# Recommendation tower on one core: ScalarE alone empties the first two units, look-ups take the high halves first, weight splits stand among comparisons

## The chip, the core and the metric

The kernel runs on one core of one Trainium2 chip. The time is the device time of one execution, in microseconds (us). Five engines work side by side, each in its own order, and wait for each other by semaphores: TensorE (PE in the profile), VectorE (DVE), ScalarE (ACT), GpSimd (POOL) and SyncE (SP), which here only issues transfers. Look-ups and products land in PSUM and are copied from there to SBUF by ScalarE or VectorE.

## What is computed

```python
# 2048 examples, 27 tables of width 128
e = stack([tbl_f[ids[:, f]] for f in range(27)], axis=1)      # (2048, 27, 128)
z = einsum('bnd,bmd->bnm', e, e)[:, i, j]                      # i, j: the 351 pairs above the diagonal
h = concatenate([z, dense_ctx], axis=1)                        # 351 + 16 = 367
h = maximum(h @ W_top1 + b_top1, 0)                            # 367 x 512
h = maximum(h @ W_top2 + b_top2, 0)                            # 512 x 256
y = h @ W_top3                                                 # 256 x 1
```

## The kernel before

**Tiling.** The 2048 examples are 8 pairs of two tiles of 128 (A and B); a pair is handled as 256 columns. Ten of the tables are small (8 or 10 chunks of 128 rows) and stay in SBUF; from the other 17 GpSimd gathers the rows, 34 indirect transfers in each pair (`indirect_dma_start`, L230), with room for one pair in `rows`.

**Small tables.** A table arrives in one of four `stage` buffers. ScalarE rounds it to `table_h` (`high_table`), VectorE subtracts to get the rest, `table_l` (`split_table`). A look-up of table k (`look_up`, L243) multiplies each chunk, high and low half in turn, by a one-hot matrix that VectorE makes from the ids (`compare`, L482, 128x2048 or 128x2560). There are two one-hot buffers, so comparison k waits for look-up k-2. Two tables share a PSUM bank (`look_up_even`, `look_up_odd`), and ScalarE (`copy_small`) carries them to `emb`.

**Gathered tables.** TensorE turns four gathered blocks at a time (`transpose`), ScalarE copies the bank to `emb` (`copy_tile(tile, block, pair)`, five for each tile). There are three such banks, `ps_t`; `TURN_BANK` says which copy must be over before a bank is written again. The even look-up of tables 0 and 1 of the next pair uses the bank of B1, the second block of tile B.

**Products.** `multiply(u, g)` makes the 27x27 products of 64 examples, one unit, with 64 small matmuls; a pair has four units. A unit leaves PSUM by 16 copies of 27 x 112 or 27 x 96 elements (`copy_blocks`, L131), shared between ScalarE and VectorE: half each for units 0 and 1. They go to `inter`, of which the parts that no copy reaches must be zero. `split_high` and `split_low` make its two halves `inter_h` and `inter_l`.

**Layers.** The weights of the first layer arrive in seven pieces, `stage_w1(j)`, in buffers that the layers use later, and are split like the tables, by ScalarE (`high_weights`) and VectorE (`split_weights`). Pieces 5 and 6 reuse the room of 0 and 1, and SyncE loads them when those two are split. `layer1` needs all of them.

**Order.** Every engine's order is written out by hand: a prologue does pair 0 and begins pair 1, then the loop body `pair(g)` runs for pairs 1 to 6, once more for 7, and a tail ends the last units and layers. The prologue's rows are the lines after the helpers: L332 to L356 on TensorE, L442 to L473 on ScalarE, L551 to L587 on VectorE. `inter` lies in the same memory as `stage`, so VectorE clears it (L574) once all tables are split, among its comparisons.

## Time and profile before

| what | value |
|---|---|
| median of 3 runs | 398.66 us (397.25 to 398.94) |
| the profiled execution | 398.65 us, its span 396.7 us |
| TensorE busy | 343.7 us, 87% |
| VectorE busy | 293.0 us, 74% |
| ScalarE busy | 191.0 us, 48% |
| GpSimd busy | 264.0 us, 67% |
| mean granted TensorE clock | 0.966 of full |

The span is the time from the first to the last instruction; some 2 us of the execution lie outside it. All times of the trace are counted from the span's start. The prologue ends, and the loop begins, with the multiplication of unit 2 of pair 0 at 70.28 us; a turn of the loop takes 42.8 us (its first transpose starts at 125.11, 167.99 and 210.71 us). The view of granted clock gives the share of full speed that TensorE got in a stretch: 0.5 and 1.0 are its two levels, 1.2 and 2.4 GHz.

### The profile page before, as it was taken

To read this page: it belongs to the slowest core of one execution; us is meant where nothing else is said; L and a number is where in the kernel's file an instruction comes from. 1 tells how busy PE (TensorE), PEld (TensorE's weight loads), DVE (VectorE), ACT (ScalarE), POOL (GpSimd) and SP (SyncE) were. 2 spreads that over 40 slices of the span, in tenths; PEclk is the share of its full clock that TensorE was granted. 3 is DMA by queue.
4 is the path that set the end of the run, shared out by engine and by line. 5 is a ranking of instruction groups with operands and counts; after the bars stand their busy time and mean duration, and the time that the engine had idled before them with its cause. 6 is when DMAs were issued, how large, how long until landed. Compare 5 with 4: busy or idle time off the path is not lost.

```text
span 396.7 us, 14609 instructions
## 1 busy us (share of the span) xinstructions
PE 343.7 (87%) x6288; PEld 323.8 (82%) x6288; DVE 293.0 (74%) x378; ACT 191.0 (48%) x515; POOL 264.0 (67%) x280
## 2 busy tenths in 40 slices
PE   0765676799899999999999999999999999999566
PEld 0764666699789998899889988999889988998465
DVE  4798788677688787977698679878797769773521
ACT  2345157453358327552566425833665156544740
POOL 6787777777777777777777777777777777710000
PEclk9999796899999999999999999999999999999869
DMA  5989149533323432333333332244234333200000
GB/s 177 279 254 323 48 114 157 125 87 85 96 58 77 109 90 69 77 93 85 87 80 77 94 97 57 75 105 91 66 79 96 85 87 80 71 18 2 6 0 2
DMA packets 24233, 37.24 MB, mean 94 GB/s; under 512 B 6672, under 2 KB 17552, under 8 KB 24208
## 3 DMA queue, kind: packets, MB, share of 16 engines
q0 software_dynamic: 8704, 17.84, 19.0%
q1 hardware_dynamic: 15360, 18.92, 17.9%
q8 instruction: 19, 0.31, 0.3%
q10 hardware_dynamic: 144, 0.12, 0.1%
q14 instruction: 6, 0.05, 0.0%
HBM read 36.85 MB, written 0.01 MB: 93 GB/s over the span
## 4 chain that ended last, share of the span: by engine, by line
PE 75%; DVE 10%; ACT 5%; DMA 4%; issue 4%; SPq 0%; DVEq 0%; ACTq 0%
PE ps_t L247 36%; PE ps_h L286 14%; PE ps_g L272 12%; DVE onehot L488 9%; PE ps_h L294 7%; PE ps_t L262 6%; DMA stage<-small 4%; ACT inter L136 2%; ACT emb L379 1%; DVE table_l L496 1%; DMA hid<-w 1%; ACT table_h L401 1%; ACT w_sb L405 0%; ACT inter_h L392 0%; SPq L163 0%
## 5 line engine op out<-in xcount | busy, mean ns | idle before, releaser
L230 POOL DMA_INDIRECT rows<-tbl,ids_sb x272 | 263.1, 967 | 84.0 <-issue 80.8
L488 DVE TENSOR_TENSOR onehot<-ids_wide,ps_rows 128x2048 fp32r<-128x2048 int32 (+1 forms) x80 | 190.0, 2390 | 41.9 <-PE ps_t L247 37.7
L247 PE MATMUL ps_t<-onehot,table_h 128*128 128x256 f32 x672 | 176.9, 299 | 28.1 <-DVE table_l L496 13.9
L247 PE MATMUL ps_t<-onehot,table_l 128*128 128x256 f32 x672 | 170.7, 290 | 0.0
L247 PEld LDWEIGHTS ps_t<-onehot,table_h 128*128 128x128 f32 x672 | 133.5, 199 | 32.3 <-issue 22.0
L247 PEld LDWEIGHTS ps_t<-onehot,table_l 128*128 128x128 f32 x672 | 133.9, 199 | 0.0
L136 ACT COPY inter<-ps_g 27x112 f32<-27x112 f32 x320 | 77.0, 241 | 44.1 <-PE ps_g L272 39.6
L136 DVE COPY inter<-ps_g 27x112 f32<-27x112 f32 x192 | 50.1, 261 | 27.3 <-PE ps_g L272 25.1
L272 PE MATMUL ps_g<-emb 128*27 128x27 f32 x4096 | 53.3, 195 | 15.4 <-issue 6.1
L272 PEld LDWEIGHTS ps_g<-emb 128*27 128x27 f32 x4096 | 44.6, 106 | 25.7 <-issue 20.9
L372 ACT COPY emb<-ps_t 128x512 f32<-128x512 f32 x33 | 27.8, 841 | 63.6 <-PE ps_t L247 63.5
L379 ACT COPY emb<-ps_t 128x512 f32<-128x512 f32 (+1 forms) x80 | 44.2, 556 | 19.1 <-PE ps_t L262 18.7
L262 PE MATMUL ps_t<-ident,rows 128*128 128x128 f32 x272 | 43.2, 277 | 1.8 <-ACT emb L379 1.8
L396 ACT ACTIVATE hid<-ps_h,b_sb 128x256 f32<-128x256 f32 x32 | 15.2, 474 | 48.9 <-PE ps_h L286 48.9
L286 PE MATMUL ps_h<-inter_h,w_sb 128*128 128x256 f32 x224 | 34.0, 293 | 4.3 <-ACT inter_h L392 4.3
L262 PEld LDWEIGHTS ps_t<-ident,rows 128*128 128x128 f32 x272 | 32.2, 142 | 3.7 <-issue 2.0
L286 PEld LDWEIGHTS ps_h<-inter_h,w_sb 128*128 128x128 f32 x224 | 30.3, 198 | 4.4 <-issue 4.4
L286 PE MATMUL ps_h<-inter_l,w_sb 128*128 128x256 f32 x224 | 32.7, 286 | 0.0
L294 PE MATMUL ps_h<-w_sb,hid 128*128 128x256 f32 x128 | 30.9, 386 | 0.6 <-ACT hid L396 0.6
L518 DVE TENSOR_TENSOR inter_l<-inter,inter_h 128x448 fp32r<-128x448 f32 x32 | 19.9, 623 | 14.5 <-ACT inter_h L392 14.2
L286 PEld LDWEIGHTS ps_h<-inter_l,w_sb 128*128 128x128 f32 x224 | 29.8, 193 | 0.0
L294 PEld LDWEIGHTS ps_h<-w_sb,hid 128*128 128x128 f32 x128 | 23.1, 190 | 3.5 <-ACT hid L396 0.8
(22 smaller groups left out, 75.4 us busy)
## 6 DMA issues: line engine op xcount, KB each, us to landing
ids_wide<-ids_small SPq DMA_DIRECT2D x80, 128.0 KB
rows<-tbl,ids_sb POOLq DMA_INDIRECT x272, 2.8
stage<-small SPq DMA_DIRECT2D x8, 512.0 KB, 9.4
stage<-small SPq DMA_DIRECT2D x2, 640.0 KB, 8.5
hid<-w SPq DMA_DIRECT2D x5, 256.0 KB, 8.6
w_sb<-w SPq DMA_DIRECT2D x2, 256.0 KB, 8.9
w_sb<-w SPq DMA_DIRECT2D x1, 512.0 KB, 4.1
inter<-dense_ctx SPq DMA_DIRECT2D x8, 32.0 KB, 1.8
```

What stands on the lines that cost most here:

```text
L136: last = copy(inter[QUAD * q:QUAD * q + FEATURES, 0:n, b:b + SETS], ps_g[u % 2][QUAD * j:QUAD * j + FEATURES, :, q * SLOT:q * SLOT + n] .r ...
L230: nc.gpsimd.indirect_dma_start(rows[:, s, i, :], None, large_tables[i], bass.IndirectOffsetOnAxis(ap=ids_sb[:, t * LARGE + i:t * LARGE + i ...
L247: last = nc.tensor.matmul(to, part[:, CHUNK_AT[k] + c, :], onehot[:, k % 2, c, :], start=(c == 0 and part is table_h), stop=(c == TABLE_CH ...
L262: last = nc.tensor.transpose(bank[:, i * P:(i + 1) * P], rows[:, s, 4 * k + i, :], ident[:, :])
L272: last = nc.tensor.matmul(ps_g[u % 2][QUAD * j:QUAD * j + FEATURES, c, 0:FEATURES], one, one, start=True, stop=True)
L286: last = nc.tensor.matmul(ps_h[c % 2][:, 0:WIDE], w1_sb[:, j, c * P:(c + 1) * P], part[:, j, :], start=(j == 0 and part is inter_h), stop= ...
L294: last = nc.tensor.matmul(ps_h[s][:, 0:HID2], hid1[:, j, s * P:(s + 1) * P], w2_sb[:, j, :], start=(j == 0), stop=(j == H_CHUNKS - 1))
L372: nc.scalar.copy(emb[:, :, LARGE + k:LARGE + k + 2], ps_t[TURN_BANK[f"S{k}"]][:, :].rearrange("p (f b) -> p b f", f=2)).then_inc(turn_out ...
L379: nc.scalar.copy(emb[:, s * P:(s + 1) * P, 4 * k:4 * k + n], ps_t[TURN_BANK["AB"[s] + str(k)]][:, 0:n * P].rearrange("p (f b) -> p b f", f ...
L396: nc.scalar.activation(hid1[:, c, :], ps_h[c % 2][:, 0:WIDE], ACT.Relu, bias=b1_sb[:, c:c + 1]).then_inc(layer1_out, 1)
L488: nc.vector.tensor_tensor(onehot[:, k % 2, 0:n, :], ids_wide[:, k % IDS, :].unsqueeze(1).to_broadcast([P, n, WIDE]), ps_rows[:, first:firs ...
L518: nc.vector.tensor_tensor(inter_l[:, :, unit_of(u)], inter[:, :, unit_of(u)], inter_h[:, :, unit_of(u)].bitcast(fp32), ALU.subtract).then_ ...
```

## The change

**VectorE.** The clearing of `inter` and the copies of units 0 and 1 of pair 0 are gone from its prologue. The split of table 2 stands before comparison 2. The seven splits of the weights, which stood in a row behind comparison 1 of pair 1, are spread among comparisons 0 to 3 of pair 1.

**ScalarE.** It copies a tensor of zeros, which GpSimd makes, over `inter`, before `copy_small(8, 0)`; it carries all 16 blocks of units 0 and 1; weight pieces 5 and 6 are rounded behind the copies of both units, and tile B's blocks 1 and 2 are copied between the units.

**TensorE.** A look-up runs all high halves, then all low halves, in every pair. For pair 0 it waits for `table_high` before the high halves and for `table_split` before the low ones. `transpose(1, 2, 0)` stands before the second multiplication.

**SyncE.** Ids of tables 2 and 3 of pair 1 and the context rows are loaded before weight pieces 5 and 6; `b1`, `b2` and `w3` no longer wait for four weight splits, only `w2` does.

**Waits.** The waits for the weights, which stood once before the loops, stand in `layer1`, `layer2`, `layer1_act` and `score`, so they are in the loop body.

```diff
@@ sync
-            load_ids(0, 1)
-            load_ids(1, 1)
+            for k in range(4):
+                load_ids(k, 1)
+            load_ctx(0)
             for j in range(5, SLOT):
                 sp.wait_ge(w1_split, j - 4)
                 sp.dma_start(stage_w1(j), w1[:, j, :]).then_inc(w1_in[j], 16)
-            load_ctx(0)
-            sp.wait_ge(w1_split, 4)
             sp.dma_start(b1_sb[:, :], b1).then_inc(weights_in, 16)
-            sp.dma_start(w2_sb[:, :, :], w2).then_inc(weights_in, 16)
...
+            sp.wait_ge(w1_split, 4)
+            sp.dma_start(w2_sb[:, :, :], w2).then_inc(weights_in, 16)
@@ gpsimd
+            nc.gpsimd.memset(zero[:, :], 0.0).then_inc(zero_made, 1)
@@ tensor
             def look_up(k, to, g):
                 pe.wait_ge(onehot_ready, g * SMALL + (k + 1))
-                for c in range(TABLE_CHUNKS[k]):
-                    for part in (table_h, table_l):
+                for part in (table_h, table_l):
+                    if isinstance(g, int) and g == 0:
+                        pe.wait_ge(table_high if part is table_h else table_split, k + 1)
+                    for c in range(TABLE_CHUNKS[k]):
...
             def layer1(c, g):
+                if c == 0:
+                    pe.wait_ge(w1_split, SLOT)
...
             def layer2(s, g):
+                pe.wait_ge(weights_in, 16 * 4)
...
             transpose(1, 1, 0)
+            transpose(1, 2, 0)
             multiply(1, 0)
-            transpose(1, 2, 0)
...
-            pe.wait_ge(w1_split, SLOT)
-            pe.wait_ge(weights_in, 16 * 4)
@@ scalar
             def layer1_act(c, g):
+                act.wait_ge(weights_in, 16 * 4)
...
+            act.wait_ge(zero_made, 1)
+            act.wait_ge(table_split, SMALL)
+            nc.scalar.copy(inter[:, :, :].rearrange("p m b -> p (m b)"), zero[:, :].to_broadcast([P, SLOT * WIDE])
+                           ).then_inc(inter_zero, 1)
             copy_small(8, 0)
             copy_tile(0, 4, 0)
+            act.wait_ge(sides_in, 16)
+            for j in range(5):
+                high_weights(j)
             act.wait_ge(inter_zero, 1)
-            act.wait_ge(sides_in, 16)
-            for j in range(SLOT):
-                high_weights(j)
-            tile_b(0)
-            act.wait_ge(weights_in, 16 * 4)
+            copy_tile(1, 0, 0)
+            unit(0, 0, range(QUADS))
+            copy_tile(1, 1, 0)
+            copy_tile(1, 2, 0)
+            split_high(0, 0)
+            unit(1, 0, range(QUADS))
+            split_high(1, 0)
+            high_weights(5)
+            copy_tile(1, 3, 0)
+            high_weights(6)
+            copy_tile(1, 4, 0)
@@ vector
             def score(s, g):
+                dve.wait_ge(weights_in, 16 * 4)
...
-            dve.sem_inc(unit_out_dve, 2)
+            dve.sem_inc(unit_out_dve, 2 + UNITS // 2)
...
             split_table(1)
+            split_table(2)
             compare(2, 0)
-            split_table(2)
             compare(3, 0)
...
-            dve.wait_ge(table_split, SMALL)
-            nc.vector.memset(inter[:, :, :], 0.0).then_inc(inter_zero, 1)
             compare(8, 0)
             compare(9, 0)
             compare(0, 1)
+            split_weights(0)
+            split_weights(1)
+            split_weights(2)
             compare(1, 1)
-            for j in range(SLOT):
-                split_weights(j)
-            unit(0, 0)
+            split_weights(3)
+            split_weights(4)
             split_low(0, 0)
-            unit(1, 0)
             compare(2, 1)
+            split_low(1, 0)
+            split_weights(5)
             compare(3, 1)
-            split_low(1, 0)
-            dve.wait_ge(weights_in, 16 * 4)
+            split_weights(6)
```

What stands in a row on VectorE in the prologue, from its first comparisons (`onehot`) over the table splits (`table_l`) to the copies of the units (`inter<-ps_g`). Before:

```order
L488 TENSOR_TENSOR onehot<-ids_wide,ps_rows 128x2048 x2
L496 TENSOR_TENSOR table_l<-stage,table_h 128x1024 x2
L488 TENSOR_TENSOR onehot<-ids_wide,ps_rows 128x2048
L496 TENSOR_TENSOR table_l<-stage,table_h 128x1024
L488 TENSOR_TENSOR onehot<-ids_wide,ps_rows 128x2048
...
L496 TENSOR_TENSOR table_l<-stage,table_h 128x1280
L574 MEMSET inter 128x1792
L488 TENSOR_TENSOR onehot<-ids_wide,ps_rows 128x2560 x2
L488 TENSOR_TENSOR onehot<-ids_wide,ps_rows 128x2048 x2
L501 SCALAR_TENSOR_TENSOR w_sb<-hid,sides,w_sb 128x512 x2
```

And of the changed kernel:

```order
L508 TENSOR_TENSOR onehot<-ids_wide,ps_rows 128x2048 x2
L516 TENSOR_TENSOR table_l<-stage,table_h 128x1024 x3
L508 TENSOR_TENSOR onehot<-ids_wide,ps_rows 128x2048 x2
...
L516 TENSOR_TENSOR table_l<-stage,table_h 128x1280
L508 TENSOR_TENSOR onehot<-ids_wide,ps_rows 128x2560 x2
L508 TENSOR_TENSOR onehot<-ids_wide,ps_rows 128x2048
L521 SCALAR_TENSOR_TENSOR w_sb<-hid,sides,w_sb 128x512 x2
```

The third split has moved ahead of comparison 2, and comparison 8 follows the last table split with no clearing between.

What stands in a row on ScalarE from the copy of tables 6 and 7 to the copy of tile B's block 1. `emb` copies of 128x256x2 are `copy_small`, those of 128x128 are `copy_tile`. Before:

```order
L372 COPY emb<-ps_t 128x256x2
L379 COPY emb<-ps_t 128x128x4
L372 COPY emb<-ps_t 128x256x2
L379 COPY emb<-ps_t 128x128
L405 ACTIVATE w_sb<-hid,sides 128x512 x2
L405 ACTIVATE w_sb<-w_sb,sides 128x512 x2
L405 ACTIVATE w_sb<-hid,sides 128x512 x3
L379 COPY emb<-ps_t 128x128x4
...
L379 COPY emb<-ps_t 128x128x4
L392 CAST inter_h<-inter 128x7x64
```

And of the changed kernel:

```order
L376 COPY emb<-ps_t 128x256x2
L383 COPY emb<-ps_t 128x128x4
L475 COPY inter<-zero 128x1792
L376 COPY emb<-ps_t 128x256x2
L383 COPY emb<-ps_t 128x128
L412 ACTIVATE w_sb<-hid,sides 128x512 x2
L412 ACTIVATE w_sb<-w_sb,sides 128x512 x2
L412 ACTIVATE w_sb<-hid,sides 128x512
L383 COPY emb<-ps_t 128x128x4
...
L383 COPY emb<-ps_t 128x128x4 x2
L398 CAST inter_h<-inter 128x7x64
```

The zeros now stand ahead of the copy of tables 8 and 9, two of the seven weight pieces have left the row ahead of tile B, and the copies of tile B's blocks 1 and 2 stand together. Behind the last row shown stand unit 1, its split, and the two weight pieces.

## Rows read from the trace of the kernel before

**Rows 1.** The page: TensorE's busy time, and the chain that ended last, by engine

```profile
PE 343.7 (87%) x6288; PEld 323.8 (82%) x6288; DVE 293.0 (74%) x378; ACT 191.0 (48%) x515; POOL 264.0 (67%) x280
...
PE 75%; DVE 10%; ACT 5%; DMA 4%; issue 4%; SPq 0%; DVEq 0%; ACTq 0%
```

**Rows 2.** Chain of waits from 8 to 80 us, in order: start, us, what

```profile
25.12 8.11 DMA stage<-small
...
33.26 1.27 ACT table_h L401
...
36.04 2.27 DVE onehot L488
...
40.15 0.51 DVE inter L574
...
41.62 2.77 DVE onehot L488
...
44.53 7.70 PE ps_t L247 x40
...
55.31 2.95 DMA hid<-w
...
58.28 1.39 ACT w_sb L405 x2
...
62.84 3.78 PE ps_t L247 x16
...
69.65 0.39 ACT emb L379
...
70.28 1.05 PE ps_g L272 x67
71.33 1.97 issue
```

**Rows 3.** Timeline of VectorE: start, us, engine, line, operation, count, idle before

```profile
9.77 2.54 DVE L496 TENSOR_TENSOR table_l<-stage,table_h 128x1024 fp32r<-128x1024 f32 x2
14.95 2.29 DVE L488 TENSOR_TENSOR onehot<-ids_wide,ps_rows 128x2048 fp32r<-128x2048 int32 x1 [2.65 <-PE ps_t L247]
17.20 1.23 DVE L496 TENSOR_TENSOR table_l<-stage,table_h 128x1024 fp32r<-128x1024 f32 x1
...
40.15 1.55 DVE L574 MEMSET inter<- 128x1792 f32 x1 [0.44 <-DVE table_l L496]
...
60.38 2.18 DVE L136 COPY inter<-ps_g 27x112 f32<-27x112 f32 x8
```

**Rows 4.** Timeline of ScalarE, same columns

```profile
16.12 1.05 ACT L401 CAST table_h<-stage 128x1024 fp32r<-128x1024 f32 x1 [5.08 <-DMA stage<-small]
...
52.91 1.33 ACT L405 ACTIVATE w_sb<-hid,sides 128x512 fp32r<-128x512 f32 x2
...
60.17 2.01 ACT L136 COPY inter<-ps_g 27x112 f32<-27x112 f32 x8
62.21 0.58 ACT L379 COPY emb<-ps_t 128x512 f32<-128x512 f32 x1
62.69 0.57 ACT L392 CAST inter_h<-inter 128x448 fp32r<-128x448 f32 x1
```

**Rows 5.** Busy time by stretch: PE, PEld, DVE, ACT, POOL, then granted clock

```profile
41.00:44.50 3.50, 0.04 (x1) 0.00 (x0) 3.50 (x3) 1.08 (x2) 2.67 (x3) 0.89 0.23 59
44.50:48.00 3.50, 3.47 (x16) 3.50 (x17) 2.61 (x1) 0.00 (x0) 2.81 (x3) 0.50 0.22 56
```

**Rows 6.** Chain of waits from 118 to 168 us, a turn of the loop

```profile
by line: PE ps_t L247 45.0%; PE ps_g L272 18.8%; PE ps_h L286 13.4%; PE ps_h L294 7.3%; PE ps_t L262 6.9%; DVE onehot L488 5.7%; issue 2.4%; ACT emb L379 0.8%
...
143.84 2.66 PE ps_t L247 x20
```

**Rows 7.** List of waits over the whole span: total us, times, longest

```profile
POOL rows L230 <- PE ps_t L262: 1.8, 6, 0.3
```

More of the change, by code:

```diff
@@ L71, in tower @@
         sides = sb("sides", [P, 2, SLOT])
+        zero = sb("zero", [P, 1])
         row_int = sb("row_int", [P, 8 + 10], int32)
@@ L109, in tower @@
         const_zero = sem("const_zero")
+        zero_made = sem("zero_made")
         const_made = sem("const_made")
@@ L206, in _ @@
                         load_ctx(g)
-                    if k >= 2 or g > 1:
+                    if k >= 4 or g > 1:
                         load_ids(k, g)
@@ L333, in _ @@
             for k in range(0, SMALL, 2):
-                pe.wait_ge(table_split, k + 1)
                 look_up_even(k, 0)
-                pe.wait_ge(table_split, k + 2)
                 look_up_odd(k + 1, 0)
@@ L381, in copy_tile, with unit @@
                                ).then_inc(turn_out, 1)
-            def unit(u, g):
+            def unit(u, g, which=None):
+                if which is None:
+                    which = (2, 3) if u < UNITS // 2 else (1, 2, 3)
                 act.wait_ge(unit_done, g * UNITS + (u + 1))
-                copy_blocks(nc.scalar.copy, u, (2, 3) if u < UNITS // 2 else (1, 2, 3), unit_out_act)
+                copy_blocks(nc.scalar.copy, u, which, unit_out_act)
             def split_high(u, g):
@@ L510, in copy_first, with unit @@
                                       ).then_inc(first_out, 1)
-            def unit(u, g):
+            def unit(u, g, which=None):
+                if which is None:
+                    which = (0, 1) if u < UNITS // 2 else (0,)
                 dve.wait_ge(unit_done, g * UNITS + (u + 1))
-                copy_blocks(nc.vector.tensor_copy, u, (0, 1) if u < UNITS // 2 else (0,), unit_out_dve)
+                copy_blocks(nc.vector.tensor_copy, u, which, unit_out_dve)
             def split_low(u, g):
```

## The prediction

> **What bounds the kernel now.** I read the page first: TensorE is busy for 87% of the span and carries 75% of the chain that ended last [rows 1]. A turn of the loop confirms it: in the chain from 118 to 168 us all but 5.7% (comparisons), 2.4% (issue) and 0.8% (ScalarE) is TensorE's [rows 6]. The change leaves each turn's work alone, so it can win only in the prologue, before the loop's first multiplication at 70.28 us [rows 2]. The second view is therefore the chain from 8 to 80 us [rows 2]. There the end passes from table loads to ScalarE (33.26), VectorE (36.04 to 44.4), TensorE (44.53), then a weight load (55.31), ScalarE (58.28), and TensorE again at 62.84. Timelines of VectorE and ScalarE [rows 3, 4] give the durations and show who waits. The third view is the clock: TensorE was idle for 3.5 us ahead of 44.53, was granted 0.89 of full clock there, and ran at 0.50, its 1.2 GHz level, from 44.5 to 48 [rows 5]. So 40 look-up matmuls took 7.70 us [rows 2] where 20 take 2.66 at 2.4 GHz in the loop [rows 6].
>
> GpSimd's gathers could be a hidden floor under an earlier TensorE. They waited for TensorE 6 times, 1.8 us in all [rows 7], and TensorE's list has no wait for them: they are ahead. I cost them at nothing for a shift of some microseconds.
>
> **Step 1: split 2 ahead of comparison 2.** Before, comparison 2 ran at 14.95, and split 2 at 17.20 [rows 3]. Table 2 lands at 16.12 and its high half takes 1.05, to 17.17 [rows 4]. In the new order VectorE stands idle from 12.3 (9.77 + 2.54, rows 3) to 17.2, then splits (1.2), and comparison 2 starts at 18.4 and ends at 20.65. Comparison 3 ends at 22.85, split 3 at 24.0. High halves first let look-up 0 start at about 9.8, as early as split 0 [rows 3], and finish look-up 1 by 16.6 (two at 3.4); TensorE then has nothing until 20.65. An idle of that length came with the lower clock at 44.5 [rows 5], so I take look-up 2 at 1.2 GHz, 3.4 us (16 matmuls took 3.78 with their first latency at 62.84, rows 2). Comparison 4 must wait for it, to 24.3. Before, it and split 4 (2.2 and 1.2, together 3.4) ended at 25.12, when table 8's load could go [rows 2], so it had started at 21.7. **Delay so far 2.6 us.** SyncE loads table 8 when split 4 is over, now at 27.7. If it takes the same 8.11 us, the high half (1.27) ends at 37.1, split 8 at 38.6 (1.5, split 2's 1.23 scaled from 1024 to 1280 elements), comparison 7 (2.2 from start to start, 14.95 to 17.20 in rows 3) at 40.8, split 9 at 42.25.
>
> **Step 2: no clearing on VectorE.** It cost 1.55 us with 0.44 of idle ahead [rows 3]. Comparison 8 can start at 42.25 right behind split 9; before it started at 41.62 [rows 2]. So of the 2.6 lost, 2.0 are won back, **0.6 us later**. The clearing on ScalarE has no row; the nearest are the memset (1.55) and a high half of 1280 elements (1.27 in rows 2), which scaled to 1792 gives 1.8. It stands between copies that end near 44 and look-up 9, which ends near 50, so either end costs nothing; uncovered it would cost 1.8.
>
> **Step 3: clock and look-ups 8 and 9.** Before, TensorE idled 3.5 us ahead of look-up 8. Now look-up 7 runs from 40.8 to 42.8, a transpose group follows, and comparison 8 is ready at 45.0 (2.77, rows 2). Idle 1.8 us, and I take the clock to stay at 2.4 GHz. Look-up 8 then ends at 47.7 (2.66, rows 6), comparison 9 at 47.8, look-up 9 at 50.5. Before it ended at 52.23 (44.53 + 7.70). **1.7 us earlier.** Bounds: if the clock falls all the same, 52.7; if tables land sooner and VectorE is never kept waiting, comparison 8 starts at 40.3, and look-up 9 ends at 48.6.
>
> **Step 4: ScalarE from look-up 9 to tile B's block 1**, whose copy frees the bank for the look-up at 62.84. Before: copies to 52.91, five weight pieces, a wait for piece 5 (loaded at 55.31, landed 2.95 later), pieces 5 and 6 (1.39), tile B0, unit 0 shared with VectorE (2.01 beside 2.18), B1 (0.58) [rows 2 to 4]. Now: copies 0.7, five pieces at 0.67 each (two took 1.33) 3.3, B0 0.58, sixteen unit copies 2 x 2.01 = 4.0, B1 0.6: 9.2 us, to 59.7. Each operation follows some 0.03 to 0.06 sooner than its duration says, so I take 59.5: **3.3 us earlier**. The DMA wait and two pieces (4.1 us) are gone, one half of a unit (2.0) is added. Pieces 5 and 6 cost nothing while they hide behind units.
>
> The Trainium skill speaks against this step: its page "PSUM — Partial Sum Buffer", section Specifications (TRN2), says that ScalarE and VectorE can read PSUM side by side at full bandwidth if their banks differ. The trace agrees that sharing pays. Its page "VectorE: DVE Perf Modes", section The TRN2 errata, gives a ScalarE copy from PSUM 172 cycles plus one for each element, 237 ns for 112; by that figure the two units would be about 0.5 us cheaper, and the sum 395.7.
>
> **Step 5: ScalarE to tile B's block 4**, for which the loop's first multiplication waits. Behind 59.5: B2 0.58, split 0.57, unit 1 4.0, split 0.57, piece 5 0.67, B3 0.58, piece 6 0.67: 7.6, so B4 starts at 67.1, where it started at 69.65 [rows 2]. TensorE's own way there (62.84 to 69.65, 6.8 us) would end at 66.3; ScalarE has become the later by 0.8. VectorE's comparison 3 of pair 1 waits for that look-up and not for ScalarE; split 6 ends near 70, and `layer1` needs it some 10 us later. **2.5 us earlier.**
>
> **Step 6: waits and order in the loop.** Each turn gains three waits on TensorE, four on ScalarE, two on VectorE, for counts long reached. Behind the ones on TensorE queue all its matmuls, and everybody waits for them. The loop already has such register and wait instructions, and all "issue" in its chain is 2.4% of 50 us, 1.2 us [rows 6]. Low bound 0; high bound the 0.24 between the copy at 69.65 and 70.28, on each. I take 0, the end that this row is nearer to: a turn's waits together cost no more than 1.2 us now. High halves first changes no count: 16 weight loads and 16 matmuls as before, nothing. SyncE now has ids 2 and 3 and the context ahead of pieces 5 and 6; they wait for comparison 8 (45.0) at most, before the weight splits at 52; nothing. The second transposition ahead of a multiplication: 0.4 either way, hidden behind ScalarE.
>
> **The sum.** 398.65 (profiled) - 2.5 = 396.15; I say 396.2. The profiled execution stands at the median, 398.66, so nothing is to be shifted.
>
> **Rivals.**
> *Everything better* (0.24). Loads that are issued later find emptier queues and land in less than 8.11 us; each microsecond won moves comparison 8 and all behind it, up to 1.9 us. Also the 1.97 us "issue" in the first multiplication [rows 2] may shrink, with weights loaded earlier. Against: nothing in VectorE's row shows a shorter landing. Time 393.8 to 395.3. The Trainium skill's page "Runtime: NRT & Kernel Launch", section Instruction fetch mechanics, calls the crossing of an instruction block mostly hidden; by that the 1.97 could vanish. The trace does not agree where it stands now.
> *The clock falls anyway, or the delay is larger* (0.22). Look-ups 8 and 9 take 7.70 from 45.0, to 52.7, 2.2 later than in my sum: 398.3, no change. For it: by my own sum TensorE still pauses for about 2 us ahead of look-ups 7 and 8 each, which leaves it little work there.
> *Slower* (0.08). The waits in the loop are not free. At 0.24 each, three on TensorE in seven turns cost 5.0 us: 401.2. It decides from 0.21 each (4.5 us, 2.5 given back and 2 lost). Against: [rows 6].
> *The middle case* (0.46): 396.2, between 395.3 and 397.0.
>
> **How the numbers follow.** A measurement can tell about 0.5% here, 2 us: faster is below 396.67, slower above 400.65. Of the middle case some 0.33 lies below that line; with 0.24 it makes 0.57 faster. Same 0.33: the rest of the middle and most of the clock case. Slower 0.10: the waits and 0.02 of unforeseen loss. The range takes in both cases beside the middle and leaves out the loop's waits and the best end: 393.9 to 398.9.
>
> **What would show it.** Right: VectorE idle from 12.3 to 17.2; comparison 8 starting at 42.3 (40.3 to 43); granted clock 1.0 from 41 to 50; sixteen unit copies in a row on ScalarE; the even look-up of pair 1 at 59.5; the first multiplication of the loop at 67.8; turns of 42.8 us. Wrong: clock at 0.5 behind 45; a turn longer than 42.9 us; TensorE waiting for rows or for weight splits.

## The result, and the profile after

The changed kernel takes **393.16 us** (median of 4 runs, 392.83 to 394.33) where the kernel before took 398.8 beside it (4 runs, 397.25 to 399.15): ratio 0.9871, 95% interval 0.9837 to 0.9905. A second series of ten runs gave 393.72 against 396.88, 0.9928 (0.9881 to 0.9975). Forecast were 396.2 us, a ratio of 0.994, and a range from 393.9. The direction was right. The gain came out over twice as large in the first series (5.6 us for 2.5) and the time below the range; in the second the gain was 3.2 us and the time just below the range, and the interval holds the ratio that was forecast. Of x_clear_on_vector, b_units_act and b_late_entry below, one run of ten was a slow one: it is in their medians and ranges, but not in their ratios.

The page of the changed kernel: busy time, instruction fetches, chain by engine.

```profile
PE 342.4 (88%) x6288; PEld 322.7 (83%) x6288; DVE 286.8 (73%) x361; ACT 195.6 (50%) x532; POOL 265.1 (68%) x281
...
q8 instruction: 18, 0.29, 0.3%
...
PE 72%; DVE 5%; ACT 5%; issue 2%; ACTq 0%; DVEq 0%
```

TensorE has the same 6288 matmuls and the same busy time, less 1.3 us [rows 1]. The chain's shares can't be set beside those of before: they add up to 84%, since the chain of the changed kernel can be followed back only to 57.67 us, and that of before to 0.68. Its first piece:

```profile
57.67 0.01 issue
```

From the loop's entry to the end, which both chains cover, VectorE has 20.7 us in both and ScalarE 12.2; issue fell from 10.9 to 7.7 us, and TensorE's own part rose from 280.7 to 281.8. VectorE's timeline, as in [rows 3]:

```profile
17.45 1.23 DVE L516 TENSOR_TENSOR table_l<-stage,table_h 128x1024 fp32r<-128x1024 f32 x1 [4.48 <-ACT table_h L408]
...
24.63 2.29 DVE L508 TENSOR_TENSOR onehot<-ids_wide,ps_rows 128x2048 fp32r<-128x2048 int32 x1 [0.42 <-PE ps_t L252]
...
36.41 1.49 DVE L516 TENSOR_TENSOR table_l<-stage,table_h 128x1280 fp32r<-128x1280 f32 x1 [0.56 <-ACT table_h L408]
...
41.42 5.55 DVE L508 TENSOR_TENSOR onehot<-ids_wide,ps_rows 128x2560 fp32r<-128x2560 int32 x2
```

VectorE stands idle for 4.48 us ahead of split 2, as forecast, and comparison 4 starts at 24.63 (forecast 24.3). Comparison 8 starts at 41.42: the delay has been made up and 0.2 us more, since no clearing stands before it. SyncE's transfers, with the loads of tables 8 and 9 and of weight pieces 5 and 6:

```profile
28.08 1.47 SPq L170 DMA_DIRECT2D stage<-small  x2
...
51.90 1.55 SPq L199 DMA_DIRECT2D hid<-w  x2
```

ScalarE, as in [rows 4]:

```profile
35.10 1.28 ACT L408 CAST table_h<-stage 128x1280 fp32r<-128x1280 f32 x1
...
44.53 1.70 ACT L475 COPY inter<-zero 128x1792 f32<-128x1792 f32 x1
...
53.90 4.01 ACT L138 COPY inter<-ps_g 27x112 f32<-27x112 f32 x16
57.94 1.07 ACT L383 COPY emb<-ps_t 128x512 f32<-128x512 f32 x2
...
59.36 4.02 ACT L138 COPY inter<-ps_g 27x112 f32<-27x112 f32 x16
...
65.73 0.37 ACT L383 COPY emb<-ps_t 128x128 f32<-128x128 f32 x1
```

Table 8 is rounded at 35.10 with no idle ahead: it landed at most 7.0 us after 28.08, not 8.11 [rows 2]. The clearing takes 1.70 and has idle behind it. Both units are 16 copies in a row, and tile B's last copy starts at 65.73 instead of 69.65. The stretches of [rows 5] after the change:

```profile
41.00:44.50 3.50, 3.14 (x17) 2.77 (x16) 3.50 (x3) 1.33 (x2) 2.89 (x3) 0.53 0.29 81
44.50:48.00 3.50, 3.50 (x28) 3.36 (x29) 3.27 (x2) 1.73 (x2) 2.59 (x4) 0.98 0.35 86
```

The lower clock now falls on look-up 7. Look-ups 8 and 9 run at 2.4 GHz and end at 49.7, where the kernel before ended them at 52.2. TensorE's timeline at the loop's entry:

```profile
58.57 2.08 PE L252 MATMUL ps_t<-onehot,table_h 128*128 128x256 f32 x8 [2.49 <-ACT emb L383]
...
66.36 2.00 PE L277 MATMUL ps_g<-emb 128*27 128x27 f32 x128 [1.78 <-ACT emb L383]
...
71.82 1.84 PE L277 MATMUL ps_g<-emb 128*27 128x27 f32 x128
```

The loop's first multiplication starts at 66.36, 3.9 us sooner than at 70.28, and its 128 matmuls run in one piece, where 1.97 us of issue stood in them [rows 2]. A turn of the loop has not changed (its chain from 112 to 162 us, as in [rows 6]):

```profile
by line: PE ps_t L252 45.1%; PE ps_g L277 18.2%; PE ps_h L293 13.4%; PE ps_t L267 7.5%; PE ps_h L302 7.3%; DVE onehot L508 5.7%; issue 2.3%; ACT emb L383 0.8%
...
137.54 2.66 PE ps_t L252 x20
```

**Where the 5.82 us between the profiled executions (398.65 and 392.83) lie.** Mark in each trace the start of the loop's first multiplication, the same instruction one turn on (117.19 and 111.05) and in the last pair (371.60 and 365.25). Up to the first mark the new kernel wins 3.92 us, in the first turn (46.91 against 44.69) 2.22, in the six turns behind it 0.21, and behind the last mark it loses 0.53. The first turn wins less than the 3.37 us of stalls that are gone. The changed kernel's turn, which has none, ran at 1.2 GHz for 3.4 us, from 68.5 to 71.9. TensorE had been at work since 66.36, behind an idle of 1.78 us, and was busy throughout. The stretch, with the granted clock (0.57) behind the engines' busy times:

```profile
68.00:72.00 4.00, 3.92 (x42) 3.60 (x41) 1.61 (x6) 3.40 (x13) 3.09 (x4) 0.57 0.33 96
```

The profiled execution is the fastest of its four, and not typical in all. In the one profiled in the second series (r_after, 396.01 us) the loop begins at 70.13, no sooner than before, and only the first turn is shorter (44.4).

### The profile page after: what moved, and what is told of

Its sections match the earlier page's. It is cut to its first block, busy times and chain, and to the rows that moved or that the text cites. A ratio compares the mean times of both kernels' runs of the same rounds, so it can differ in the third digit from the quotient of the medians.

```text
span 390.8 us, 14649 instructions
## 1 busy us (share of the span) xinstructions
PE 342.4 (88%) x6288; PEld 322.7 (83%) x6288; DVE 286.8 (73%) x361; ACT 195.6 (50%) x532; POOL 265.1 (68%) x281
## 4 chain that ended last, share of the span: by engine, by line
PE 72%; DVE 5%; ACT 5%; issue 2%; ACTq 0%; DVEq 0%
PE ps_t L252 32%; PE ps_h L293 14%; PE ps_g L277 12%; PE ps_h L302 7%; PE ps_t L267 6%; DVE onehot L508 5%; ACT inter L138 3%; ACT emb L383 1%; ACT inter_h L398 1%; ACT w_sb L412 0%; ACT hid L403 0%; DVE hid L546 0%; DVE hid L549 0%; ACTq L494 0%; DVEq L545 0%
## 5 line engine op out<-in xcount | busy, mean ns | idle before, releaser
L252 PE MATMUL ps_t<-onehot,table_h 128*128 128x256 f32 x672 | 102.1, 297 | 24.9 <-DVE onehot L508 20.0
L252 PEld LDWEIGHTS ps_t<-onehot,table_h 128*128 128x128 f32 x672 | 88.0, 196 | 28.4 <-issue 16.0
L138 ACT COPY inter<-ps_g 27x112 f32<-27x112 f32 x336 | 81.1, 241 | 41.7 <-PE ps_g L277 38.1
L252 PE MATMUL ps_t<-onehot,table_l 128*128 128x256 f32 x672 | 96.9, 290 | 0.0
L252 PEld LDWEIGHTS ps_t<-onehot,table_l 128*128 128x128 f32 x672 | 89.9, 199 | 0.0
L277 PEld LDWEIGHTS ps_g<-emb 128*27 128x27 f32 x4096 | 44.7, 105 | 24.8 <-issue 19.8
L138 DVE COPY inter<-ps_g 27x112 f32<-27x112 f32 (+1 forms) x176 | 45.9, 261 | 23.8 <-PE ps_g L277 21.9
L403 ACT ACTIVATE hid<-ps_h,b_sb 128x256 f32<-128x256 f32 x32 | 15.2, 476 | 49.7 <-PE ps_h L293 49.7
```

The source lines that it names most:

```text
L138: last = copy(inter[QUAD * q:QUAD * q + FEATURES, 0:n, b:b + SETS], ps_g[u % 2][QUAD * j:QUAD * j + FEATURES, :, q * SLOT:q * SLOT + n] .r ...
L252: last = nc.tensor.matmul(to, part[:, CHUNK_AT[k] + c, :], onehot[:, k % 2, c, :], start=(c == 0 and part is table_h), stop=(c == TABLE_CH ...
L277: last = nc.tensor.matmul(ps_g[u % 2][QUAD * j:QUAD * j + FEATURES, c, 0:FEATURES], one, one, start=True, stop=True)
L403: nc.scalar.activation(hid1[:, c, :], ps_h[c % 2][:, 0:WIDE], ACT.Relu, bias=b1_sb[:, c:c + 1]).then_inc(layer1_out, 1)
```

## The experiments

Each kernel ran beside the kernel before on the same chip. The medians of the kernel before lay between 396.9 and 398.8 us, so a difference of less than 2 us between kernels of different series says little. One series held x_share_units, x_clear_on_vector and x_compare2_first; one x_alternate, x_hoist, b_units_act and r_compare2_first; one x_splits_row, x_pieces_ahead, b_clear_on_act and x_cast8_early. "Comparison 8", "entry" (the loop's first multiplication), the first turn's length and the issue stalls over 0.3 us in that turn come from the profiled execution. Rows named r_ repeat the kernel above them.

| kernel | median (range, runs) | ratio, 95% | comp. 8 | entry | 1st turn | stalls |
|---|---|---|---|---|---|---|
| before | 398.8 | 1 | 41.62 | 70.28 | 46.9 | 3.37 |
| changed | 393.16 (392.8 to 394.3, 4) | 0.9871, 0.984 to 0.991 | 41.42 | 66.36 | 44.7 | 0 |
| r_after | 393.72 (391.9 to 397.5, 10) | 0.9928, 0.988 to 0.998 | 43.75 | 70.13 | 44.4 | 1.58 |
| b_clear_on_act | 393.96 (392.5 to 397.1, 8) | 0.9911, 0.987 to 0.995 | 38.81 | 66.24 | 45.0 | 2.02 |
| r_clear_on_act | 393.92 (392.0 to 395.0, 6) | 0.9890, 0.985 to 0.993 | 38.73 | 65.78 | 45.2 | 2.62 |
| x_clear_on_vector | 397.22 (394.8 to 401.8, 10) | 0.9974, 0.994 to 1.001 | 44.09 | 70.21 | 44.3 | 1.43 |
| x_pieces_ahead | 396.70 (393.6 to 398.8, 10) | 0.9951, 0.992 to 0.999 | 41.61 | 69.92 | 46.1 | 1.50 |
| x_share_units | 397.03 (395.5 to 398.6, 10) | 0.9991, 0.997 to 1.001 | 41.61 | 65.62 | 48.8 | 4.31 |
| r_share | 397.52 (1) | | 41.24 | 65.24 | 49.3 | 4.21 |
| b_units_act | 398.16 (395.1 to 401.2, 10) | 0.9988, 0.995 to 1.003 | 40.84 | 68.99 | 44.3 | 0.95 |
| x_hoist | 397.35 (395.8 to 400.7, 10) | 0.9995, 0.996 to 1.003 | 42.97 | 70.53 | 44.7 | 0.81 |
| x_splits_row | 393.11 (392.3 to 395.3, 6) | 0.9888, 0.986 to 0.992 | 41.97 | 66.88 | 42.8 | 0 |
| x_alternate | 393.66 (392.5 to 394.6, 4) | 0.9889, 0.984 to 0.994 | 41.12 | 66.06 | 44.3 | 1.04 |
| x_compare2_first | 391.62 (390.5 to 392.4, 4) | 0.9850, 0.980 to 0.990 | 40.39 | 65.52 | 44.8 | 1.39 |
| r_compare2_first | 391.52 (390.4 to 394.6, 4) | 0.9849, 0.978 to 0.992 | 40.03 | 64.96 | 44.3 | 1.14 |
| x_cast8_early | 390.56 (388.7 to 391.5, 4) | 0.9814, 0.977 to 0.986 | 38.84 | 63.73 | 44.6 | 1.75 |
| r_cast8_early | 389.42 (388.9 to 392.7, 6) | 0.9790, 0.975 to 0.983 | 39.14 | 64.05 | 43.2 | 0 |

### The clearing, taken back and made alone

```diff
@@ x_clear_on_vector, against the changed kernel (the copy of zeros is gone from ScalarE)
             split_table(9)
+            dve.wait_ge(table_split, SMALL)
+            nc.vector.memset(inter[:, :, :], 0.0).then_inc(inter_zero, 1)
@@ b_clear_on_act, against the kernel before (GpSimd makes zero, VectorE's memset is gone)
+            nc.scalar.copy(inter[:, :, :].rearrange("p m b -> p (m b)"), zero[:, :].to_broadcast([P, SLOT * WIDE])
+                           ).then_inc(inter_zero, 1)
             copy_small(8, 0)
```

> The changed kernel with inter cleared by VectorE between split 9 and comparison 8, as before. Step 2 of the prediction: comparison 8 starts 2.0 us later (43.4 against 41.42) and all behind it, so 395.2. Rival: the clock, which fell to 0.50 from 41.2 to 44.6 in the changed kernel, falls at another moment and adds or hides a microsecond: 394 to 396.5. If the clearing had been hidden on VectorE, 393.2.

> The kernel before with one part of the change: inter is cleared by ScalarE ahead of the copy of tables 8 and 9, from a tensor of zeros that GpSimd makes, and not by VectorE. Theory (VectorE feeds the look-ups, and comparison 8 waits for it): comparison 8 starts at about 39.7 us in place of 41.62, look-up 9 ends 1.9 us sooner; but weight piece 5 and the rest of ScalarE's row behind follow, as its load waits for splits which now start sooner by the same: the loop begins about 1.9 us sooner, 396.5 where the kernel before has 398.5. Rival (parts don't work alone, as the units by ScalarE alone did not): 398, no change.

> The kernel before with the clearing of inter moved to ScalarE, once more. Theory (VectorE's row ahead of comparison 8 sets look-ups 8 and 9, and with 1.55 + 0.44 us less of it TensorE idles too shortly for the clock to fall in most executions): comparison 8 at 38.8 to 39.7 us, look-ups 8 and 9 together 5.3 us and not 7.7, ratio 0.990, 394. Rival (the clock is lowered in many executions all the same): 0.995 or more, 396.3.

Taking it back costs 3.5 us against the ten runs of the changed kernel (1.8 by the ratios, whose intervals overlap); alone in the kernel before it gives 4.3 and 4.5 (398.24 and 398.37 beside it). **One part by itself brings as much as the whole change.** That does not make the others worth nothing: in the changed kernel three more of them, taken back, cost some 3 to 4 us each by the medians, and one, taken back, wins 2. The prices of the parts do not add up. VectorE and then the chain of waits of b_clear_on_act:

```profile
38.81 5.55 DVE L495 TENSOR_TENSOR onehot<-ids_wide,ps_rows 128x2560 fp32r<-128x2560 int32 x2
```

```profile
41.77 2.63 PE ps_t L250 x20
...
44.51 2.63 PE ps_t L250 x20
...
50.87 3.40 DMA hid<-w
```

Comparison 8 comes 2.8 us sooner: 2.0 from the clearing and its idle, as step 2 has it, the rest from table 8, which was rounded 0.8 us sooner (32.49). Look-ups 8 and 9 take 5.3 us together and not 7.70 [rows 2]. So 5.1 us are won at the end of look-up 9, and 4.0 of them reach the loop's entry (the wait for piece 5's load has grown to 3.40). The expectation had 1.9 us, since it left out the clock. In x_clear_on_vector the same stretch is back at the low clock:

```profile
47.00:51.00 4.00, 4.00 (x21) 4.00 (x22) 2.58 (x1) 0.00 (x0) 3.03 (x4) 0.57 0.44 90
```

This trace alone would not show it, as r_after's looks the same (comparison 8 at 43.75, entry at 70.13). All 18 traces together do: of the four with the clearing on VectorE, look-ups 8 and 9 took 6.5 to 7.7 us in three and 5.3 in one (b_units_act, where the lower clock fell on look-up 7); of the fourteen with it on ScalarE they took 5.3 in thirteen, and 6.8 in r_after.

### Weight pieces 5 and 6

```diff
@@ x_pieces_ahead, against the changed kernel
-            for j in range(5):
+            for j in range(SLOT):
                 high_weights(j)
...
-            high_weights(5)
             copy_tile(1, 3, 0)
-            high_weights(6)
             copy_tile(1, 4, 0)
```

> The changed kernel, but ScalarE rounds all seven weight pieces in a row ahead of tile B, as the kernel before does. Theory (a chain through ScalarE sets the loop's entry, and pieces 5 and 6 with the wait for piece 5's load were on it): rounding of piece 5 waits until about 55.5 us, both are over at 56.9, the copy of tile B's block 1 ends near 62, the even look-up of pair 1 starts near 62.1 (58.57 in the changed kernel) and the loop's first multiplication near 69.5 (66.36): about 3 us longer than the changed kernel, 396. Rival (the gain comes from the clearing and the clock, ScalarE has slack): the even look-up moves, but the loop's first multiplication by less than 1 us, and the time stays at 393 to 394.

As the theory has it. ScalarE waits for the load again, and all behind it is late by that:

```profile
55.59 1.33 ACT L412 ACTIVATE w_sb<-hid,sides 128x512 fp32r<-128x512 f32 x2 [1.87 <-DMA hid<-w]
56.83 0.56 ACT L383 COPY emb<-ps_t 128x512 f32<-128x512 f32 x1
```

The even look-up of pair 1 starts at 61.96 and the loop at 69.92, 3.6 us after the changed kernel's 66.36 (3.4 with comparison 8 at the same time).

### Who carries the units

```diff
@@ x_share_units and r_share, against the changed kernel, on ScalarE; VectorE gets units 0 and 1 back
-            unit(0, 0, range(QUADS))
+            unit(0, 0)
...
-            unit(1, 0, range(QUADS))
+            unit(1, 0)
```

> The changed kernel with units 0 and 1 of pair 0 shared between ScalarE and VectorE again (8 copies each), VectorE's standing ahead of the two low splits. ScalarE's row gets 4 us shorter: block B1 is copied by about 56.5 instead of 58.5, and the even look-up of pair 1 starts at 56.5. Theory: TensorE's own way to the loop (7 us) then decides, ScalarE is ready earlier, and the instruction stall comes back in its place: the loop's first multiplication starts near 63.5 with a stall of 1.5 to 2 us, gain about 2 us, 391.2. Rival: VectorE's weight splits and comparison 2 and 3 come later by its 4.4 us and eat the gain: 393.2 or more.

> The kernel with shared units (x_share_units) once more, one look. TensorE's program in it is that of the changed kernel word for word, yet its profile had a stall of 3.10 us at 69.99 and one of 1.21 at 104.19. Theory R: another pattern of stalls this time, and a time 1 to 4 us off 396.1. Theory L or any theory by which the kernel sets it: the same two stalls within 0.5 us.

> The kernel before with one part of the change alone: ScalarE carries all 16 blocks of units 0 and 1 of pair 0, VectorE none; the weight pieces stay where they were, all seven ahead of tile B. So far TensorE stalled for instructions at the same matmul of the loop's first multiplication (the 592nd or 593rd of the program) in the four profiles with shared units (1.97, 2.44, 3.10, 2.81 us) and in none of the four where ScalarE alone empties units 0 and 1. Theory U (the stall goes with the sharing): none above 0.5 us here. By the prediction's working ScalarE's row is 4 us longer and the loop is entered 1.5 to 2 us later than before (near 72); with the stall of 2 gone the time is that of the kernel before, within 1 us. Theory T (the stall goes with the moment at which the loop is entered or with something else in the change): the stall stays near 2 us, and the time is 1.5 to 2 us above the kernel before.

This one surprised. With shared units the loop begins **sooner**, at 65.62 and 65.24, as ScalarE is relieved; yet the time is 3.3 to 3.9 us longer. TensorE of x_share_units, and the granted clock there:

```profile
65.62 1.28 PE L277 MATMUL ps_g<-emb 128*27 128x27 f32 x103 [2.57 <-ACT emb L383]
69.99 0.53 PE L277 MATMUL ps_g<-emb 128*27 128x27 f32 x25 [3.10 <-issue]
```

```profile
67.00:71.00 4.00, 1.01 (x27) 0.95 (x28) 2.38 (x4) 0.43 (x2) 3.08 (x4) 0.54 0.38 99
71.00:75.00 4.00, 4.00 (x102) 3.78 (x102) 1.35 (x4) 3.04 (x12) 3.09 (x4) 0.60 0.23 65
```

After 103 of the 128 matmuls TensorE stands for 3.10 us (2.81 in r_share) with nothing to wait for in its program, and comes back at half its clock: the first turn takes 48.8 and 49.3 us. TensorE's own program is the same as in the changed kernel, where nothing stalls there. So in the changed kernel units by ScalarE alone are worth 3 to 4 us, and the traces show them in the first turn: 4.3 us of stalls and 6.8 us at 1.2 GHz (9.9 in r_share), where the changed kernel had none and 3.4. In the kernel before (b_units_act, with VectorE's halves of units 0 and 1 given to ScalarE) they bring nothing measurable: pieces 5 and 6 are still ahead of tile B. Neither theory of its expectation fits: 0.95 us of stall remain, and the entry came at 68.99 and not near 72, in part since look-ups 8 and 9 ran at full clock in this execution.

### The waits for the weights

x_hoist puts the waits of TensorE, ScalarE and VectorE back ahead of the loops.

```diff
@@ tensor
             transpose(1, 4, 0)
+            pe.wait_ge(w1_split, SLOT)
+            pe.wait_ge(weights_in, 16 * 4)
             with pe.Fori(1, PAIRS - 1) as g:
```

> The changed kernel with the waits for the weights once before the loops again, on TensorE, ScalarE and VectorE, instead of in every turn. Step 6 of the prediction takes the waits in the loop at 0: loop turn 42.8 us with and without. TensorE then waits before the loop for the split of weight piece 6 (68.5 us in the changed kernel) instead of entering at 66.4, so 0 to 2.2 us later: 393.2 to 395.5. Rival: the waits in the loop cost 0.1 or more each, then a turn is 0.3 us shorter and the time up to 2 us lower.

Its turns take 42.4 to 42.8 us, those of the changed kernel 42.8: nine waits in each turn cost nothing that can be seen. But hoisted, the wait lies on the path:

```profile
70.53 2.04 PE L277 MATMUL ps_g<-emb 128*27 128x27 f32 x128 [4.44 <-DVE w_sb L520]
```

ScalarE was done at 67.7; TensorE waits for the last weight split, 2.6 us more. The median, 397.35, is 3.6 to 4.2 us above the changed kernel's and beyond what was expected (395.5 at most); in the profiled execution comparison 8 was 1.5 us late as well. The wait in `layer1` is what allows pieces 5 and 6 to be late.

### Orders that cost nothing

x_alternate lets each chunk's high and low half follow each other again; x_splits_row puts weight splits 0 to 4 in a row.

```diff
@@ x_splits_row
-            split_weights(0)
-            split_weights(1)
-            split_weights(2)
             compare(1, 1)
-            split_weights(3)
-            split_weights(4)
+            for j in range(5):
+                split_weights(j)
```

> The changed kernel with high and low half in turn in every look-up again, and in pair 0 one wait for the split table ahead of each, as before. The prediction costs high halves first at nothing in the loop. In the prologue only look-up 0 starts some 1 us later, and VectorE is idle from 12.9 to 17.4 all the same. Expected: loop turn 42.8 us, time within 0.7 us of the changed kernel (393.2 to 393.7 in two series). Rival: high halves first hide a split in later look-ups too; then 1 to 2 us more.

> The changed kernel, but weight splits 0 to 4 stand in a row behind comparison 1 of pair 1, no longer three ahead of it. Theory: comparison 1 of pair 1 is done by 55 us in either order and the look-up that needs it starts at 62, and piece 5 is loaded 0.7 us later but has some 8 us of slack: no change against the changed kernel, 393 to 394. Rival (where the splits stand decides when piece 5 arrives or when VectorE is free): split_low(0), at 59.51 in the changed kernel, and the comparisons 2 and 3 behind it move by the same 0.7 us or more, and the time by 1 us or more.

393.66 and 393.11 us: neither order costs or wins anything that can be measured here. From comparison 8 to the loop's entry both take 24.9 us, as the changed kernel does.

### Split 2, and table 8 sooner

```diff
@@ x_compare2_first, against the changed kernel
-            split_table(2)
             compare(2, 0)
+            split_table(2)
@@ x_cast8_early, on top of it, on ScalarE
+            high_table(8)
             copy_small(4, 0)
             copy_tile(0, 1, 0)
             copy_tile(0, 2, 0)
-            high_table(8)
             high_table(9)
```

> The changed kernel with comparison 2 of pair 0 ahead of the split of table 2 again, as before. Step 1 of the prediction: the swap leaves VectorE idle from 12.9 to 17.4 and costs 2.6 us at comparison 4. Without it comparison 2 runs at about 14, comparison 4 starts at 21.7 or sooner, table 8 is loaded some 3 us earlier, and comparison 8 starts at 39.5 to 40.5 (41.42 in the changed kernel). If all behind it follows, the time is 1 to 2 us below the changed kernel's 393.2, near 391.7. Rival: from comparison 8 on the table loads or the loop's entry decide, and the time stays within 0.5 us of 393.2.

> The changed kernel with comparison 2 ahead of split 2 once more, on the same chip as the other three: the fastest so far, 391.62 us median of 4. Expected 390.5 to 392.5 again, 1 to 2 us below the changed kernel, with comparison 8 starting at 40.4 and no instruction stall in the loop's first multiplication. If its median is within 0.5 us of 393.5, the gain of the first series was chance.

> The version with comparison 2 ahead of split 2, and in addition ScalarE rounds table 8 ahead of the copies for look-up 5 (it stood behind them, and began at 34.07 and 33.69 us in two executions). Theory (each microsecond by which comparison 8 comes sooner shows in the time): table 8 has landed by about 32.5, split 8 starts some 1.2 us sooner, comparison 8 at 39.2 (40.39 before), and the time is about 1 us shorter, 390.6. Rival (the table's landing is the limit, or holding back the copies delays look-ups 6 and 7 by as much as it gives): no change, 391.6, or up to 1 us longer.

> The changed kernel with comparison 2 ahead of split 2 and table 8 rounded ahead of the copies for look-up 5, once more. Theory: 390.6 again, ratio 0.981, comparison 8 at about 38.8 us and the loop's first multiplication at about 63.7. Rival (the first series was lucky by the clock): 391.5, no better than the version with comparison 2 first alone.

The old place of split 2 is worth about 2 us, and the result is faster than the changed kernel. Comparison 4 starts 2.9 us sooner (21.77 for 24.63), of which 1.0 to 1.4 reach comparison 8, as ScalarE's copies for look-up 5 hold back the rounding of table 8 (34.07 and 33.69). Rounding it ahead of them gives another 1 to 2 us by the medians, though the intervals of the ratios overlap. ScalarE and SyncE of x_cast8_early:

```profile
32.51 1.26 ACT L408 CAST table_h<-stage 128x1280 fp32r<-128x1280 f32 x1 [3.46 <-DMA stage<-small]
```

```profile
25.74 1.46 SPq L170 DMA_DIRECT2D stage<-small  x2
```

Here ScalarE does wait for the table, so its landing is seen: 6.8 us after the load was issued. This is the **fastest version**, 390.56 and 389.42 us.

### What settled little

b_late_entry adds seven small ScalarE copies ahead of tile B's last copy in the kernel before, to delay the loop's entry alone. b_pad200 and x_pad200 let TensorE count up a semaphore that nobody reads 200 times ahead of its first look-up, to shift its program.

```diff
@@ x_pad200
+            for _ in range(200):
+                pe.sem_inc(pad, 1)
```

> The kernel before, with seven small ScalarE copies (96 elements into columns of emb that nobody reads, some 0.25 to 0.3 us each, 1.8 to 2.1 in all) ahead of the copy of tile B's block 4 that opens the loop. Nothing else is changed. Theory A (the 1.97 us issue stall in the loop's first multiplication is a delay counted from the loop's entry, so that waiting for ScalarE and waiting for instructions overlap): the first multiplication starts about 1.8 us later, at 72.1, the stall shrinks to 0.2 or less, and the time is that of the kernel before within 0.5 us. Rival B (the stall belongs to the load on the transfer queues at 62 to 73 us, or to the number of instructions run): it stays near 2 us, and the time is 1.8 to 2.1 us longer, about 400.6.

> The changed kernel with 200 increments of a semaphore nobody waits for ahead of TensorE's first look-up, where it idles until 10.3 us; they make about 100 instructions and do no work. They move every later instruction of TensorE by some 100 places against the places where its program is fetched block by block. Theory L: the stall at 54.7 us in the second multiplication (1.29 in the changed kernel) moves some 50 matmuls earlier, and the loop's first two multiplications may get stalls or not; time 393.2 to 397. Theory R: stalls as at random; mean time as r_after within 1 us. A theory of no role for the fetch: 393.2, the same gaps as the changed kernel.

> The kernel before with the same 200 increments ahead of its first look-up, where TensorE idles until 11.1 us. Theory L: its stalls of 1.97 us (at 73.3) and 1.41 us (at 107.2) move or vanish, and the time falls by up to 3.4 us, to 394 to 398.8. Theory R: the time stays within 1 us of the kernel before. If the two stalls vanish here and the time falls by their 3.4 us, the part of the gain that the prediction did not have comes from where the blocks end and not from the change's own work.

b_late_entry: 397.36 us (393.87 to 400.43, 10 runs), 0.9988 (0.9955 to 1.0021). The copies fitted into ScalarE's own idle time, 1.55 us there in the kernel before, so the entry was not delayed (69.25) and the question not put.

The pads were no clean shift either. The increments took long enough for the first look-up to start at 31.8 us in place of 10, and then the first turn took 47.5 and 47.0 us, and **each** from the second to the sixth 49.5 to 52.1: 453.99 us with the change (1.1477, 1.1378 to 1.1576) and 458.32 without (1.1557, 1.1469 to 1.1646). The page and the chain of x_pad200:

```profile
q8 instruction: 64, 1.05, 1.0%
```

```profile
182.15 3.08 issue
```

The changed kernel fetches 18 packets of instructions of this queue, none of them between 107 and 327 us; x_pad200 fetches 64, nine of them between 200 and 250 us, and stalls for them.

## Why the prediction missed

**What bounds the kernel** was right. Turns are the same, and GpSimd is ahead (it waited for TensorE's transposes 11 times, 3.4 us in all, 1.8 in [rows 7]). Nearly all of the gain is in the prologue and in its echo in the first turn.

**Step 1** was right on its mechanism and on the delay at comparison 4. Undone, it gives 2 us. Its last term was too large: table 8 was taken to land after 8.11 us, and took 7.0 at most (6.8 where it is seen). That is 0.8 us at comparison 8, 41.42 for 42.25. No row had shown the shorter landing.

**Step 2** held: 2.0 us at comparison 8, the copy on ScalarE 1.70 (forecast 1.8) and hidden. What the place is worth in the end is 3.5 to 4.4 us, since the clock of look-ups 8 and 9 hangs on it, which step 3 counts.

**Step 3** held in its term: look-ups 8 and 9 at 2.4 GHz, 5.3 us from start to end, finished at 49.7 for 50.5; the 0.8 is step 1's. Its picture did not: a clock of 1.0 from 41 to 50 was to be the sign of it, but the clock was at 0.5 from 41.2 to 44.6, on look-up 7, and back in time. That part was luck. What the step did not say either is that this differs between executions. In r_after ScalarE rounded table 8 only at 37.45, held by look-up 5's copies after a stretch at 1.2 GHz; comparison 8 came at 43.75, and look-ups 8 and 9 took 6.8 us:

```profile
44.50:48.00 3.50, 2.88 (x14) 2.51 (x13) 3.50 (x2) 2.77 (x3) 2.59 (x4) 0.50 0.22 61
```

That execution took 396.01 us. The rival "the clock falls anyway" is thus real, in one traced execution of two. Ten runs spread over 5.6 us, and their mean granted clock goes with it: the four at 0.951 to 0.961 took 395.1 to 397.5 us, the six at 0.965 to 0.974 took 391.9 to 393.8. Where in them the clock fell was not traced.

**Steps 4 and 5** named the right path, and x_pieces_ahead, expected from them at 69.5, entered the loop at 69.92. From comparison 8 to the entry they were 0.6 us too long (25.55 for 24.94), most of it in step 5: its row of ScalarE took 7.2 us, not 7.6, since operations in a row follow each other sooner than their durations say (two tile copies take 1.07, not 1.16). The page "PSUM — Partial Sum Buffer" of the Trainium skill, section Specifications (TRN2), which has both engines read PSUM side by side, spoke against step 4. The trace agrees on ScalarE's path (0.7 to 1.1 us at the entry); the time went the other way, for a reason outside the copies.

**Step 6** held: waits in the loop 0, order of the halves 0.

**The sum** is where the prediction failed: *it left the kernel's issue stalls as they were*. "398.65 - 2.5" takes the whole gain at the loop's entry and nothing behind it. Entry 1.4 us sooner than forecast is one part of the miss (steps 1, 4 and 5); the larger is the first turn, 2.2 us shorter, where 1.97 and 1.41 us of issue were gone (and TensorE's own time in the chain rose by 0.8). In r_after the entry gave nothing and the first turn 2.5 us, so the term that was left out is the one that both traced executions have. The rival "everything better" named the stall of 1.97, but its time, 393.8 to 395.3, goes only 2.4 us below the sum, hardly more than the 1.9 of tables landing sooner; with the stall in it the bound would have been 396.2 - 1.9 - 1.97 = 392.3, and the range would have held the result. The page "Runtime: NRT & Kernel Launch" of the Trainium skill, section Instruction fetch mechanics, calls the crossing of a block mostly hidden; the traces show no stall at this matmul in the changed kernel and 3.10 us in x_share_units, with the same instructions on TensorE.

**What the stall waits for** can be read from the traces. The fourth packet of instructions of q8 starts 3.0 us ahead of the loop's entry in the changed kernel (63.4) and 3.5 in r_after (66.6), but 0.4 us behind it in the kernel before (70.7) and 2.0 behind in x_share_units (67.6). So it is in all 18 traces without pads: in the eleven without this stall it starts 2.4 to 6.1 us ahead of the entry, in the seven with it from 0.4 ahead to 2.0 behind, and in each of those TensorE goes on 2.3 to 2.7 us after the packet's start. So far as the traces show, the stall is the wait for a late fetch.

**Stays open** why that fetch comes late: no experiment moved it alone. A full transfer queue does not explain it by itself. The DMA share was near 1 from 60 to 70 us in the kernel before, but 0.38 around the stall of x_share_units. Open, too, is why the changed kernel's first turn had 3.4 us at 1.2 GHz and x_splits_row's had none.

## What to carry to other kernels

Price a step of a prologue by what it does to the engine that is fed, clock included: 2.0 us taken off VectorE's row brought 4.3 (b_clear_on_act), as TensorE paused 1.55 us there and not 3.49, and went on at 2.4 GHz. Where a profile shows issue stalls on the bounding engine at program places that are passed once, keep both ends in the range, stall stays and stall goes, for any change that moves when that place is reached. And take a bundle of edits apart, in both directions: here one of them, alone, brought as much as the whole bundle, others, taken back one by one, cost nearly as much, one cost 2 us, and the best kernel (0.979) drops that one.

## What the runs showed of the hardware

**Stalls sit at fixed places.** In all traces TensorE's longer issue stalls stand at the same few matmuls of its program, counted from its start: 340, 592, 718, 1089, 1215, 5395 and 6153 (two to either side; the pads apart). Which of them stall, and for how long (0.3 to 3.1 us), differs by kernel and by execution. The one at 592 stalled in all seven traces of the kernel before, its variants and the two versions with shared units (0.31 to 3.10 us), and in none of the eleven traces of the others. The one at 1089 differs between executions of one kernel: r_after had 1.08 us there, the first profile of the changed kernel nothing. r_share, again, had both stalls of x_share_units (2.81 and 1.40 for 3.10 and 1.21).

**Stalls and clock are two prices.** The first turn took 42.8 us with no stall and full clock (x_splits_row), 44.6 with 1.75 us of stall and full clock (x_cast8_early), 44.7 with no stall and 3.4 us at 1.2 GHz (the changed kernel), and 48.8 with 4.31 us of stall and 6.8 us at 1.2 GHz (x_share_units). That the stall brings the lower clock is not shown: r_clear_on_act stalled for 2.62 us in this turn and kept the full clock, and in r_share the clock fell at 64.9, ahead of the stall.

**Instructions ahead of a loop can slow its turns.** 200 more increments on TensorE ahead of the loop turned 42.8 us a turn into about 51, in the kernel before and in the changed one alike, with nine fetches of instructions in 50 us where the changed kernel had none. Why the fetches begin was not tested.
